# Mixing matmuls of chunks 2 to 15 as three fp32r products, split by GpSimd and VectorE

## What was changed

In chunks 2 to 15 the mixing is three fp32r products for each of the former fp32 ones. The weights are split once (ScalarE and VectorE). `scale_y` writes in place and now stands ahead of `place` in VectorE's step. GpSimd copies the scaled values to fp32r (`high_y`) at the head of its step, ahead of `scatter`. VectorE subtracts that copy (`split_y`) after `place`. The matmuls and the load of a later chunk wait for `y_split` where they waited for `y_scaled`. The semaphore `rw1_in` is merged into `consts_in`, and `rw1_split` becomes `weights_high`.

```diff
...
@@ -1184,7 +1183,10 @@
         eps = sb("eps", [P, 1])
         root = sb("root", [P, 1])
         row_ids = sb("row_ids", [P, B * NC, TT])
-        yt = sb("yt", [P, KC, CH])
+        w_out_high = sb("w_out_high", [P, KC, C], F32R)
+        w_out_low = sb("w_out_low", [P, KC, C], F32R)
+        yt_high = sb("yt_high", [P, KC, CH], F32R)
+        yt_low = sb("yt_low", [P, KC, CH], F32R)
         xb = sb("xb", [P, SUBS, TT, C])
         z = sb("z", [P, SUBS, TT, C])
         x1 = sb("x1", [P, ROUND, TT, ROW])
...
@@ -1235,9 +1237,11 @@
         sums_in, recip_done = kept.sums_in, kept.recip_done
         recips_out, recip_in = kept.recips_out, kept.recip_in
         y_scaled = kept.y_scaled
+        y_high = sem("y_high")
+        y_split = sem("y_split")
         x1_turned = sem("x1_turned")
         high_done = sem("high_done")
-        rw1_split = sem("rw1_split")
+        weights_high = sem("weights_high")
         x1t_split = sem("x1t_split")
         hid_ready = sem("hid_ready")
         hid_done = sem("hid_done")
...
@@ -1334,7 +1338,7 @@
 
                     if is_first(c):
                         ready(sp, mixed, 4)
-                    ready(sp, y_scaled, count(c, KC, 2 * KC))
+                    ready(sp, y_split, count(c, 1))
                     ready(sp, biased, count(c, 1, 2))
                     load(chunk[3])
                     if chunk[3] == BATCHES[1].start:
...
@@ -1367,6 +1371,11 @@
                 nc.gpsimd.tensor_tensor(xb[:, sub], xr[sub], b_out[:].unsqueeze(1).broadcast_to([P, TT, C]),
                                         ALU.add).then_inc(biased, 1)
 
+            def high_y(c):
+                ready(pool, y_scaled, count(c, KC, KC))
+                ready(pool, mixed, count(c, 2))
+                nc.gpsimd.tensor_copy(yt_high[:], yk[c[1] % SUBS]).then_inc(y_high, 1)
+
             def scatter(c):
                 ready(pool, slots_done, count(c, 1, 1))
                 pool.sem_inc(kept.due, 1)
...
@@ -1377,6 +1386,8 @@
                     ).then_inc(scattered[c[1] % ROUND], 16)
 
             def step(c):
+                if not is_last(c, 2):
+                    high_y(after(c, 2))
                 if not is_first(c):
                     scatter(after(c, -1))
                 if not is_last(c, 2):
...
@@ -1406,15 +1417,20 @@
 
             def mix(c):
 
-                ready(pe, y_scaled, count(c, KC, KC))
-                y = (kept.yk, kept.yk1)[c[1]] if c[1] < EARLY else yt
+                if c[1] < EARLY:
+                    ready(pe, y_scaled, count(c, KC, KC))
+                    terms = [((kept.yk, kept.yk1)[c[1]], w_out, k) for k in range(KC)]
+                else:
+                    ready(pe, y_split, c[1] - EARLY + 1)
+                    ready(pe, prepared, 3)
+                    terms = [(y, w, k) for k in range(KC) for y, w in ((yt_high, w_out_high), (yt_low, w_out_high), (yt_high, w_out_low))]
                 for i in range(2):
                     if not is_first(c):
                         ready(pe, z_done, count(c, 2, i - 1))
                     for t in range(2):
-                        for k in range(KC):
+                        for n, (y, w, k) in enumerate(terms):
                             last = nc.tensor.matmul(mix_ps[i][:, t, :], y[:, k, (2 * i + t) * P:(2 * i + t + 1) * P],
-                                                    w_out[:, k], start=(k == 0), stop=(k == KC - 1))
+                                                    w[:, k], start=(n == 0), stop=(n == len(terms) - 1))
                     last.then_inc(mixed, 1)
 
             def router(c, m):
...
@@ -1470,7 +1486,7 @@
                         positions(after(c, -1))
                 if is_first(c):
                     ready(pe, set_up, SET_UP)
-                    ready(pe, prepared, 3)
+                    ready(pe, prepared, 4)
                     ready(pe, consts_in, 16 * len(loads))
                 second_layer(c)
 
...
@@ -1515,10 +1531,11 @@
                 ready(act, logits_ready, count(c, 1))
                 nc.scalar.activation(l2[:], l2_ps[:], ACT.Copy).then_inc(l2_copied, 1)
 
-            ready(act, kept.rw1_in, 16)
-            nc.scalar.activation(rw1_high[:], rw1[:], ACT.Copy).then_inc(rw1_split, 1)
+            ready(act, kept.consts_in, 48)
+            nc.scalar.activation(rw1_high[:], rw1[:], ACT.Copy).then_inc(weights_high, 1)
             ready(act, set_up, 1)
             nc.scalar.activation(root[:], eps[:], ACT.Sqrt)
+            nc.scalar.activation(w_out_high[:], w_out[:], ACT.Copy).then_inc(weights_high, 1)
             deviation((0, 0))
             norm((0, 0), range(TT))
             ready(act, consts_in, 16 * len(loads))
...
@@ -1537,10 +1554,12 @@
                 buf = c[1] % SUBS
                 ready(dve, chunk_in[buf], count(c, 48, 48, bufs=SUBS))
                 ready(dve, recip_in[buf], count(c, 16 * KC, 16 * KC, bufs=SUBS))
-                if c[1] >= 2:
-                    ready(dve, mixed, count(c, 2))
                 for k in range(KC):
-                    nc.vector.tensor_tensor(yt[:, k], yk[buf][:, k], rk[buf][:, k], ALU.mult).then_inc(y_scaled, 1)
+                    nc.vector.tensor_tensor(yk[buf][:, k], yk[buf][:, k], rk[buf][:, k], ALU.mult).then_inc(y_scaled, 1)
+
+            def split_y(c):
+                ready(dve, y_high, c[1] - EARLY + 1)
+                nc.vector.tensor_tensor(yt_low[:], yk[c[1] % SUBS], yt_high[:].bitcast(F32), ALU.subtract).then_inc(y_split, 1)
 
             def recips_of(i):
 
...
@@ -1642,15 +1661,19 @@
                     n = choose(after(c, -1))
                 if not is_last(c, 1):
                     moments_of(after(c, 1))
+                if not is_last(c, 2):
+                    scale_y(after(c, 2))
                 if not is_first(c):
                     place(after(c, -1), n)
                 if not is_last(c, 2):
-                    scale_y(after(c, 2))
+                    split_y(after(c, 2))
 
             nc.vector.memset(rw2[:, :, E:L], 0.0).then_inc(prepared, 1)
             moments_of((0, 0))
-            ready(dve, rw1_split, 1)
+            ready(dve, weights_high, 1)
             nc.vector.tensor_tensor(rw1_low[:], rw1[:], rw1_high[:].bitcast(F32), ALU.subtract).then_inc(prepared, 1)
+            ready(dve, weights_high, 2)
+            nc.vector.tensor_tensor(w_out_low[:], w_out[:], w_out_high[:].bitcast(F32), ALU.subtract).then_inc(prepared, 1)
             ready(dve, set_up, SET_UP)
             ready(dve, consts_in, 16 * len(loads))
             nc.vector.tensor_copy(before[:], before_f[:]).then_inc(prepared, 1)
```

More of the change, by code:

```diff
@@ L81, in __init__ @@
         self.y_out = [s.sem(f"y_out{i}") for i in range(2)]
-        self.rw1_in = s.sem("rw1_in")
         self.due = s.sem("due")
@@ L913, in first_rows @@
                 sp.dma_start(kept.xr[:], x_src[0]).then_inc(kept.rows_in[0], 16)
-                sp.dma_start(kept.rw1[:], a["rw1"].rearrange("(k p) n -> p k n", p=P)).then_inc(kept.rw1_in, 16)
+                sp.dma_start(kept.rw1[:], a["rw1"].rearrange("(k p) n -> p k n", p=P)).then_inc(kept.consts_in, 16)
             def first_recips():
```

## What the kernel has to compute

```python
    ...
        y = y_lat @ l2o_w.T + l2o_b
        y = y.transpose(0, 2, 1, 3).reshape(B, T, C)
        return y @ cproj_w.T + cproj_b
    ...
        logits = jax.nn.relu(x @ rw1 + rb1) @ rw2 + rb2
        vals, ids = jax.lax.top_k(logits, K)
    ...
        disp = jnp.zeros((E, CAP, Cx), x.dtype).at[ids_f, pos_c].add(xr * keep[:, None])
    ...
    x = _layernorm(x + _L0_attn_ref(x, L0_attn_c_attn_w, ...), axis=-1)
    x = _layernorm(x + _L0_ffn_ref(x, L0_ffn_rw1, ...), axis=-1)
    return x
```

## The kernel as it stood

| what | before |
| --- | --- |
| time, median of 3 runs | 2830.01 us (2829.73 to 2831.21) |
| profiled execution | 2830.7 us, span 2828.7 us |
| mixing matmuls of chunks 2 to 15, first and last start | 2082.8 and 2331.9 us |
| TensorE, 2180 to 2200 us | busy 20.00 of 20.00 us, granted clock 1.00 |
| VectorE and GpSimd, 2180 to 2200 us | busy 11.17 and 11.29 us |
| starts of `bias` on GpSimd (L1367) | 2127.34, 2146.35, 2165.32, 2184.28 us |
| idle of VectorE ahead of L1558, ended by GpSimd's L1367 | 71.4 us in 13 waits |
| step 1 of VectorE | first `place` 2095.16, its last instruction 2096.68, `scale_y` 2098.46 us |
| step 6 of VectorE | `place` 2190.51, its last instruction 2192.03 (0.16 us), `scale_y` 2192.36 us |
| GpSimd, one input, 128x512 (L1077) | 635 ns |
| GpSimd, two inputs, 128x1024 (L1367) | 2430 ns |

### Its profile

One profiled execution on the slowest core, in us unless ns is written; L12 is line 12 of the kernel. 1 busy time (PEld: TensorE's weight loads), 2 busy tenths in 40 slices (PEclk: granted clock), 3 DMA queues, 4 the chain that ended last, 5 costly groups with the idle time before them and its releaser, 6 DMA issues. The chain is left out here.

```text
span 2828.7 us, 46886 instructions
## 1 busy us (share of the span) xinstructions
PE 2703.0 (96%) x16154; PEld 1869.5 (66%) x16154; DVE 2092.8 (74%) x5500; ACT 1785.7 (63%) x3322; POOL 760.1 (27%) x721
## 2 busy tenths in 40 slices
PE   8999989999999999999999999999899996999991
PEld 7888855666655656666665666566377774999991
DVE  7888879888888888888888888887355553545444
ACT  5666626677777677766777777777654444655554
POOL 7888820100100110110110010011025553222222
PEclk9999979999999999999999999999999997999995
DMA  6878863233442442532533333431074432343317
GB/s 218 281 266 281 283 171 87 65 99 94 105 106 77 98 98 61 132 83 75 119 82 91 85 91 85 104 91 51 12 222 150 127 105 80 76 103 84 72 23 245
DMA packets 241853, 337.91 MB, mean 119 GB/s; under 512 B 37986, under 2 KB 125195, under 8 KB 240336
## 3 DMA queue, kind: packets, MB, share of 16 engines
q1 hardware_dynamic: 223952, 311.72, 38.7%
q0 software_dynamic: 17664, 23.19, 4.1%
HBM read 191.47 MB, written 152.86 MB: 122 GB/s over the span
## 5 line engine op out<-in xcount | busy, mean ns | idle before, releaser
L1048 ACT ACTIVATE att_probs<-att_score_bank 128x512 f32<-128x512 f32 (+1 forms) x2240 | 1127.3, 596 | 460.6 <-PE att_score_bank L991 450.7
L1095 DVE TENSOR_REDUCE att_partial_max<-att_max_bank 128x1 f32<-128x512 f32 x1536 | 979.6, 682 | 173.0 <-PE att_max_bank L977 171.5
L991 PE MATMUL att_score_bank<-att_q_st,att_k_st 98*128 98x512 f32 (+3 forms) x1792 | 578.9, 381 | 7.8 <-DMA att_q_st<-att_max_rows 6.0
L977 PE MATMUL att_max_bank<-att_k_st,att_q_st 96*128 96x512 f32 (+3 forms) x1792 | 570.8, 374 | 1.7 <-DVE att_partial_max L1095 0.8
L1077 POOL TENSOR_SCALAR_AFFINE_SELECT att_probs<-att_probs 128x512 f32<-128x512 f32 x256 | 162.0, 635 | 1499.1 <-ACT att_probs L1048 1499.0
L1008 PE MATMUL att_acc_bank<-att_probs,att_v_st 128*32 128x512 f32 (+3 forms) x5120 | 528.2, 536 | 0.0
L1101 DVE CUSTOM_DVE_ANT_0 att_edge_sum<-att_max_bank,first_edge 128x256 f32<-128x256 f32 (+3 forms) x1024 | 459.5, 483 | 67.6 <-PE att_max_bank L977 65.6
L991 PEld LDWEIGHTS att_score_bank<-att_q_st,att_k_st 98*128 98x128 f32 x1792 | 319.8, 190 | 163.2 <-ACT att_probs L1048 80.6
L977 PEld LDWEIGHTS att_max_bank<-att_k_st,att_q_st 96*128 96x128 f32 x1792 | 330.2, 190 | 136.3 <-DVE att_partial_max L1095 53.1
L1008 PEld LDWEIGHTS att_acc_bank<-att_probs,att_v_st 128*32 128x32 f32 x5120 | 136.7, 109 | 248.8 <-issue 140.3
L289 POOL TENSOR_TENSOR proj_op_low<-proj_turned,proj_op_high 128x512 fp32r<-128x512 f32 x192 | 244.2, 1297 | 47.3 <-ACT proj_op_high L449 44.7
(11 more groups left out here) (239 smaller groups left out, 4235.9 us busy)
## 6 DMA issues: line engine op xcount, KB each, us to landing
qk_parts<-proj_parts SPq DMA_DIRECT2D x64, 1024.0 KB, 5.2
att_k_st<-qk_parts SPq DMA_DIRECT2D x168, 256.0 KB, 6.5
att_q_st<-qk_parts SPq DMA_DIRECT2D x159, 256.0 KB, 4.5
v_tokens<-proj_v_tok SPq DMA_DIRECT2D x64, 256.0 KB, 4.6
att_v_st<-v_tokens SPq DMA_DIRECT2D x64, 256.0 KB, 7.2
y_heads<-kept_y_raw SPq DMA_DIRECT2D x64, 256.0 KB, 2.3
exp_w<-in_ew SPq DMA_DIRECT2D x16, 1024.0 KB, 8.7
first_q<-qk_parts SPq DMA_DIRECT2D x33, 256.0 KB, 4.4
```

Source lines behind the costliest of these rows:

```text
L977: last = nc.tensor.matmul(max_ps[u % MAXB][:, at:end], q_tile(n)[0:3 * L, head, tile * P:(tile + 1) * P], k_tile(g, kb)[0:3 * L, head, 0:e ...
L991: last = nc.tensor.matmul(score_ps[h % SCOREB][:, i * (CH - q0):(i + 1) * (CH - q0)], k_tile(g, kt // TT)[:, j + i, (kt % TT) * P:(kt % TT ...
L1048: nc.scalar.activation(probs[:, k % PROBS, j:j + heads, q0:CH], score_ps[h % SCOREB][:, 0:heads * (CH - q0)].rearrange("p (j n) -> p j n", ...
L1095: nc.vector.tensor_reduce(partial_max[:, m % 2, j * TT + t, kb:kb + 1], bank[:], AX.X, ALU.max).then_inc(unit_reduced, 1)
```

## On the chip

The kernel now needs 0.93% more time.

The changed kernel takes 2855.56 us (median of 4 runs, 2851.69 to 2858.48) against 2829.87 us, a ratio of 1.0093 with a 95% interval of 1.0076 to 1.0111: slower by 25.7 us.

A forecast was written before the change was run, and what follows sets the result against it. The prediction took a slack-free ring of VectorE and GpSimd, not TensorE, as the bound: 2830.0 + 16.8 (scaling in twelve steps) + 4.7 (step 1) = 2851.5, say 2851 us, range 2843 to 2862.

The forecast's parts named there:

- The ring sets the pace, without slack: VectorE and GpSimd: moments, `place`, eight scatters and bias follow one another without slack, a bias every 19.0 us.
- the ring might hide slack: VectorE and GpSimd: alternative in which their waits leave room, TensorE's gain stays, 2823 us; chance of faster 0.06.
- TensorE's gain is lost: TensorE, mixing: products save 0.47 us a chunk, 6.6 us in 14 chunks, but it idles for the normalized rows.
- The scaling costs 1.4 us a step: VectorE: `scale_y` ahead of `place` delays later scatters, bias and moments about 1.4 us; twelve steps give 16.8 us.
- GpSimd's copy costs nothing: GpSimd: copy estimated at 1.3 us runs in its idle time while VectorE does `place`, adding nothing.
- the copy of 2.43 us: GpSimd: alternative, copy as long as the two-input bias, outlasts `place` by 0.7 us a step, 9 us in all.
- The subtraction behind `place` costs nothing: VectorE: the subtraction stands behind `place`, where VectorE had to wait anyway; no time added.
- Step 1 loses 4.7 us: VectorE, step 1: `scale_y` could start only at 2098.46, `place` began at 2095.16, so `place` waits about 4.7 us.

## Afterwards

### Why the prediction was right, and where one step failed

The main cause is the order of work on VectorE. The scaling of a later chunk was put ahead of `place`, into a ring that set the pace: moments, `place`, eight scatters on GpSimd, the bias behind them on GpSimd, and the next moments, which wait for the bias. With this reorder alone, on plain fp32 products, the kernel took 2846.2 us against 2828.7 us: 17.5 of the 25.7 us lost. With the bias moved ahead of the scatters, which cuts the ring and leaves all of the change in, it took 2820.6 us.

- **The ring sets the pace, without slack: right.** VectorE waited for GpSimd's bias in 13 steps before the change (71.4 us) and in 13 after it (90.7 us). The step went from 18.96 to 20.65 us although TensorE had less to do. That the ring might hide slack, which would have given 2823 us, did not hold. TensorE's own work was shorter than the ring: with the bias moved the step took 18.15 us, and if TensorE sets the pace there, its work before is an estimated 18.54 us (0.39 us more, the gain below) in a step of 18.96 us, although it showed 20.00 of 20 us busy.
- **TensorE's gain is lost: right.** The gain was put at 0.47 us a chunk and measured as 0.39 (24 products in 2.96 us, 16 passes in 3.35 us). It went into idle time: in 20 us TensorE was busy 17.77 us where it had been busy 20.00.
- **The scaling costs 1.4 us a step: right in kind, mis-sized.** The 1.4 us were read from the one step in which the scaling took 1.36 us; from its start to that of the next instruction it is 1.21 us. With the reorder alone, `place` ended 1.25 us later, and the first scatter, which the scaling had run beside, got 0.27 us shorter. Net 0.98 us.
- **GpSimd's copy costs nothing: this step failed.** The length was about right (1.04 us, estimated at 1.3; the copy of 2.43 us that would have given 2860 us did not come), and the copy does fit into GpSimd's idle time. But it runs beside `place`, and a 128x8 comparison on VectorE waited for its end, 0.65 us in place of 0.17. With that comparison's operands in PSUM and the copy unchanged it took 0.17 us again, the step went from 20.65 to 20.16 us, and the kernel took 2847.9 us. The Trainium skill, page "SBUF — State Buffer", section "Who interferes with whom", has a rule for it: VectorE and GpSimd share one pair of SBUF ports, a `tensor_scalar` with operands in SBUF can need the pair, and of two that need it the second to come "fully blocks". The trace agrees: the comparison began at 2204.90 us, after the copy (2204.48), and ended at 2205.55, the copy at 2205.52.
- **The subtraction behind `place` costs nothing: not quite.** It runs beside the first scatter, which takes 1.21 us where it took 0.99 with the reorder alone: 0.22 us a step. The steps bear this out: with the comparison's stall removed the step is 20.16 us, with the reorder alone 19.94.
- **Step 1 loses 4.7 us: mis-sized.** The last instruction of `place`, behind a scaling that waited 4.50 us for its reciprocals, began 6.4 us later than before, and the bias behind it 6.0 us. The forecast let the scaling start at 2098.46 us, as before; it started at 2099.86, 1.4 us later, and the comparison's stall added 0.5 us here too. Of the 1.4 us, 0.4 were there at the start of the stage; the cause of the rest stays open.

The step adds up: 18.96 + 1.25 - 0.27 + 0.22 + 0.49 = 20.65 us. Twelve such steps make 20.3 us and the start 6.0 us, 26.3 us together, where 16.8 and 4.7 were predicted. The prediction of 2851 us (2843 to 2862) held the measured 2855.6 us with the cause it named. That it came within 4.6 us is partly luck: over twelve steps the scaling was put 5.0 us too high, while the comparison's stall (5.9 us) and the subtraction (2.6 us) were put at nothing and the start 1.3 us too low. All these sizes are of profiled executions; there the span grew by 28.0 us, where the medians differ by 25.7; 1.6 of the other 1.7 us lie behind the last bias, where the scatters of the last chunk but one began 22.92 us after it, before the change 21.36.

### What to carry to other kernels

Before adding or moving work in a staggered loop, look for a ring of waits across engines: where each piece in it starts as soon as the one ahead of it ends, an engine that shows 20.00 of 20.00 us busy may still not be the limit, and what is put into the ring costs time in every turn (here 1.25 us put in cost 0.98, as another piece got shorter). "In this engine's idle time" is not yet free: see which instructions of VectorE and GpSimd then run side by side on operands in SBUF. Here one move, the bias ahead of the scatters, was worth more than the arithmetic: 2820.6 us against 2855.6.

### What the runs showed of the hardware

- A 128x8 VectorE comparison with operands in SBUF grew from 0.17 to 0.65 us beside GpSimd's 1.04 us copy; with input and output in PSUM it stayed at 0.17 us. The tensor_reduce just ahead of it, also beside the copy, kept 0.22 us.
- Scatters issued by GpSimd are held up too: 0.98 us alone, 1.67 us for one that began inside a VectorE subtraction of two SBUF tensors. By the Trainium skill, page "SBUF — State Buffer", section "Who interferes with whom", an instruction of VectorE with two SBUF inputs contends with one of GpSimd that reads SBUF. The 0.69 us lost fit that if fetching a scatter's offsets from SBUF counts as such a read, which no run here shows by itself.
- The reverse order costs more: in step 0 of the changed kernel the same subtraction took 3.36 us where it takes 1.22; GpSimd's two-input bias (2080.06 to 2082.42) had begun 0.08 us ahead of it. With the bias at the head of GpSimd's step, and so over by then, it took 1.23 us there. The timeline of VectorE in the changed kernel, then in the one with the bias moved:

```profile
2080.14 3.36 DVE L1562 TENSOR_TENSOR mix_yt_low<-kept_yk,mix_yt_high 128x1024 fp32r<-128x1024 f32 x1 [1.14 <-POOL mix_yt_high L1377]
```

```profile
2079.45 1.23 DVE L1561 TENSOR_TENSOR mix_yt_low<-kept_yk,mix_yt_high 128x1024 fp32r<-128x1024 f32 x1 [1.14 <-POOL mix_yt_high L1377]
```
